# Softmax attention with stabilized exponentials: four heads at a time instead of one

## The edit

A group of four heads over a block of 512 queries takes the place of the unit, and 64 tiles of either kind make a group, worked on in 32 steps of two. The four strips of the accumulator are now the four heads, each summed in place over all 16 key tiles, so VectorE's addition of strips is gone; the fold, the copy of the accumulator, the turn of the maxima's rows and the division come once for four heads. A PV quad is one key tile of four heads; two quads are issued together in every fourth step, and 12 tiles of probabilities are kept in place of 8. Maxima and jobs share a ring of four banks. Maxima run 80 tiles ahead of the scores; 80 are computed before the first score. The maxima's rows reach the query stacks by eight transfers a group, from a copy that ScalarE makes, and GpSimd's copy is gone. The values of node 1 are projected within the bodies, where a serial break stood between node 0 and node 1.

```diff
+HEADS = 4
+GROUP = 16 * HEADS
+STEPS = GROUP // 2
+LEAD = GROUP + 16
+STACKS = 3
 M_ROW = 32
...
+RING = (3, 4, 5, 7)
+SCORE_BANKS = 3
+KEPT = 12
...
+def score_of(quad):
+    return quad % 2, quad // 2
...
+def maximum_of(j):
+    head, r = divmod(j, 16)
+    return head, r % 4, 1 - r // 4 % 2, r // 8
...
+        for i in range(self.groups):
+            if first + i not in (0, ROT_GROUP):
+                self.jobs[i, 3] = ("fold", node, b)
+            if not (self.last_of_kind and i == self.groups - 1):
+                self.jobs[i, 27] = ("rows", node, b)
+        if kind == "nas":
+            self.nas_jobs()
+        else:
+            self.rot_jobs()
+    def nas_jobs(self):
+        c, b = self.node, self.b
+        self.block_before = (c, b - 1) if b else (c - 1, NBLK - 1)
+        self.block_after = (c, b + 1) if b + 1 < NBLK else (c + 1, 0)
+        if self.block_before[0] >= 0:
+            self.jobs[0, 7] = ("turn",) + self.block_before
+            self.jobs[0, 13] = ("out",) + self.block_before
+        if self.block_after[0] < NODES:
+            self.jobs[0, 5] = ("q1",) + self.block_after
+            self.jobs[0, 9] = ("q2",) + self.block_after
+        if c + 1 < NODES:
+            self.jobs[0, 11] = ("k1", c + 1, b)
+            self.jobs[0, 15] = ("k2", c + 1, b)
+        if (c, b) == (1, 0):
+            self.jobs[0, 17] = ("v1", 1, NBLK - 1)
+            self.jobs[0, 21] = ("v2", 1, NBLK - 1)
+        if c == 0 and b or 1 <= c < NODES - 1:
+            self.jobs[1, 9] = ("v1", c + 1, b - (c == 0))
+            self.jobs[1, 15] = ("v2", c + 1, b - (c == 0))
+    def rot_jobs(self):
+        if self.b:
+            self.jobs[0, 7] = ("turn", 0, self.b - 1)
+            self.jobs[0, 13] = ("out", 0, self.b - 1)
+        if self.b + 1 < NBLK:
+            self.jobs[1, 5] = ("q1", 0, self.b + 1)
...
+                    ahead = GROUP * (x.first + i) + 2 * s + LEAD
+                    for k in range(2):
+                        if ahead + k < end_of(x.first):
+                            ring.append(ahead + k)
+                        if k == 0 and (i, s) in x.jobs:
+                            job(x, (i, s))
...
+        def send_max_rows(group):
+            sp.wait_ge(S["job_read_act"], ENDS[rows_jobs(group)][1])
+            for h in range(HEADS):
+                at = slot_at(group, h)
+                for row in (M_ROW, HALF + M_ROW):
+                    load(qst[row:row + M_ROWS, at:at + BLK].bitcast(F32), max_rows[STRIP * h:STRIP * h + M_ROWS, :],
+                         "max_rows_in")
...
-        def rows_high(job, slot):
-            at = slice(slot * BLK, (slot + 1) * BLK)
-            pool.wait_ge(S["misc_free"], job + 1)
-            pool.tensor_tensor(qst[HALF + M_ROW:HALF + M_ROW + M_ROWS, at], qst[M_ROW:M_ROW + M_ROWS, at].bitcast(F32),
-                               zeros[M_ROW:M_ROW + M_ROWS, 0:1].to_broadcast([M_ROWS, BLK]), ALU.add) \
-                .then_inc(S["rows_high"], 1)
...
-        def rows_copy(job, slot):
-            act.wait_ge(S["misc_full"], job + 1)
-            act.activation(qst[M_ROW:M_ROW + M_ROWS, slot * BLK:(slot + 1) * BLK], misc[M_ROW:M_ROW + M_ROWS, :],
-                           ACT.Copy) \
-                .then_inc(S["misc_free"], 1)
+        def rows_copy(job, group):
+            act.wait_ge(S["job_full"], job + 1)
+            need(act, S["max_rows_in"], 16 * 2 * HEADS * group)
+            act.activation(max_rows[0:P - STRIP + M_ROWS, :], job_bank(job)[0:P - STRIP + M_ROWS, :], ACT.Copy) \
+                .then_inc(S["job_read_act"], 1)
...
+                        act.wait_ge(S["st_ready"], n + 1)
+                        if n % 4 == 0:
+                            need(act, S["pv_done"], (n - KEPT) // 4 + 1)
+                        act.activation(probs[:, n % KEPT, :], ps[:, n % SCORE_BANKS, :], ACT.Exp,
+                                       scale=float(dims[kind]) ** -0.5).then_inc(S["exp_done"], 1)
+                        if k:
+                            continue
+                        if s == 1 and g not in (0, ROT_GROUP):
+                            acc_copy(g - 1)
...
+        def start_turn(n):
+            if n < len(RING):
+                return
+            before = TURNS[n - len(RING)]
+            if before < 0:
+                wait_read(pe, -1 - before)
+            else:
+                pe.wait_ge(S["tile_done"], before + 1)
...
+        def fold(g, job):
+            pe.wait_ge(S["acc_copied"], g + 1)
+            bank = start_job(job)
             for t in range(QT):
-                last = pe.transpose(misc[:, t * P:(t + 1) * P], o_part[:, i, t * P:(t + 1) * P], ident[:, :])
-            last.then_inc(S["misc_full"], 1)
-        def turn(units, job):
-            pe.wait_ge(S["heads_normed"], units)
...
+        def rows_job(g, job):
+            pe.wait_ge(S["maxparts_ready"], g + 1)
+            bank = start_job(job)
             for t in range(QT):
-                last = pe.matmul(misc[M_ROW:M_ROW + M_ROWS, t * P:(t + 1) * P], max_parts[:, i, t, :], ident_b[:, :],
-                                 start=True, stop=True)
-            last.then_inc(S["misc_full"], 1)
-        def max_tile(kind, u, i, slot, key_slot):
-            q_tile, half, m = MAX_TILE[i]
-            need(pe, S["tile_done"], 16 * u + i - TAKEN[i] + 1)
...
+        def score_tile(kind, n):
+            g, i = divmod(n, GROUP)
+            quad, head = divmod(i, HEADS)
+            half, at = score_of(quad)
+            need(pe, S["exp_done"], n - SCORE_BANKS + 1)
+            rows_at = slice(HALF * half, HALF * half + K_ROWS[kind])
+            k0, q0 = key_slot(g, head) * SLOT + at * P, slot_at(g, head)
+            pe.matmul(ps[:, n % SCORE_BANKS, :], kst[rows_at, k0:k0 + P], qst[rows_at, q0:q0 + BLK],
+                      start=True, stop=True).then_inc(S["st_ready"], 1)
+        def pv_quad(kind, n):
+            g, quad = divmod(n, 16)
+            pe.wait_ge(S["exp_done"], 4 * n + 4)
+            if quad == 0:
+                pe.wait_ge(S["acc_cleared"], 1)
+                need(pe, S["acc_copied"], g)
+            t = tokens_of(quad)
+            for h in range(HEADS):
+                if kind == "nas":
+                    value = v_nas[:, g // (2 * NBLK) % 2, t, g % 2 * HEADS + h, :]
+                else:
+                    value = v_16[:, t, (g - ROT_GROUP) % 4 * HEADS + h, :]
+                last = pe.matmul(acc[STRIP * h:STRIP * h + VW, :], value, probs[:, (4 * n + h) % KEPT, :],
+                                 start=(quad == 0), stop=(quad == 15), skip_group_check=True)
+            last.then_inc(S["pv_done"], 1)
...
+                for s in range(STEPS):
+                    n = GROUP * g + 2 * s
+                    ahead = n + LEAD
+                    if s == 0:
+                        pe.wait_ge(S["max_rows_in"], 16 * 2 * HEADS * (g + 1))
...
+                    score_tile(kind, n)
+                    if ahead < end_of(g):
+                        max_tile(ahead)
+                    if s % 4 == 1 and (s > 1 or g not in (0, ROT_GROUP)):
+                        pv_quad(kind, n // 4 - 2)
+                        pv_quad(kind, n // 4 - 1)
...
+                    score_tile(kind, n + 1)
+                    if ahead < end_of(g):
+                        max_tile(ahead + 1)
...
+        def fold_recip(kind, g, job):
+            dve.wait_ge(S["job_full"], job + 1)
+            before = [end for n, end in ENDS.items() if n < job and end[0] == "dve"]
+            if before:
+                dve.wait_ge(S["job_read_dve"], before[-1][1])
+            dve.reciprocal(recips, heads_of_bank(job)[:, :, :, dims[kind]]).then_inc(S["heads_recip"], 1)
...
+            first = (g - ROT_GROUP * (kind == "rot")) % (heads_of[kind] // HEADS) * HEADS
+            dve.wait_ge(S["heads_recip"], g + 1)
+            dve.tensor_tensor(o_tok[:, :, first * d:(first + HEADS) * d].rearrange("p t (h d) -> p t h d", d=d),
+                              heads_of_bank(job)[:, :, :, 0:d],
+                              recips.unsqueeze(3).to_broadcast([P, QT, HEADS, d]), ALU.mult) \
+                .then_inc(S["job_read_dve"], 1)
```

More of the change, by code:

```diff
@@ L50 @@
 ROT_HEADS, ROT_DIM = 16, 8
+VW = NAS_DIM + 1
 EXPERTS, RANK, FF = 8, 4, 512
@@ L90, in node_col, with tokens_of @@
     return slot_of(node) * N + blk * BLK
[L95 to L110, removed]
+def score_of(quad):
+    return quad % 2, quad // 2
+def tokens_of(quad):
+    half, c = score_of(quad)
     return QT * (c // 2) + 2 * half + c % 2
-def maxima_of(s):
-    return (1, 8 + 2 * s) if s < 4 else (2, 2 * s - 8)
+def maximum_of(j):
+    head, r = divmod(j, 16)
+    return head, r % 4, 1 - r // 4 % 2, r // 8
@@ L119 @@
 class Body:
[L126 to L130, removed]
-        self.jobs = {}
[L132 to L192, removed]
+    def __init__(self, kind, node, b, first):
+        self.kind, self.node, self.b, self.first = kind, node, b, first
```

(171 more changed lines are left out.)

655 lines of the change are left out of this document (254 added, 401 removed).

## The program it belongs to

```python
def _mha(q, k, v, wq, wk, wv, wo):          # node c of six (second layer)
    qh, kh, vh = (q @ wq), (k @ wk), (v @ wv)   # each in 8 heads of 16
    scores = einsum('bqhd,bkhd->bhqk', qh, kh) / sqrt(dh)
    attn = softmax(scores, axis=-1)
    return einsum('bhqk,bkhd->bqhd', attn, vh) @ wo
...
nodes[c] = act_w[c] * o + q                 # q of a node comes from the node before
```

## Baseline

| | |
|---|---|
| median of three runs | 3624.7 us (3583.32 to 3655.97) |
| profiled execution: own time | 3615.55 us |
| profiled execution: span | 3613.6 us |
| mean granted TensorE clock | 0.932 |
| PE, busy share of the span | 93% |
| DVE | 83% |
| ACT | 73% |
| POOL | 16% |

### One profiled run, no edit

The page is one execution under the profiler, slowest core; times in us unless marked ns, Lnnn a source line. Parts: engine busy times, 40 slices in busy tenths (PEclk is TensorE's granted clock), DMA queues, the critical chain, the costliest instruction groups (busy, mean ns, idle before and its releaser), DMA issues.

```text
span 3613.6 us, 58546 instructions
## 1 busy us (share of the span) xinstructions
PE 3368.9 (93%) x20656; PEld 1443.6 (40%) x20656; DVE 2994.8 (83%) x5910; ACT 2644.2 (73%) x4923; POOL 566.4 (16%) x1426
## 2 busy tenths in 40 slices
PE   7968999999999999999999999999946999999996
PEld 3533444444444434444444444444422344444434
DVE  4247999799999999999999999999965799999974
ACT  2325888788888888888888888888823688888872
POOL 3401111111111111111111111111100111111110
PEclk7567999999999999999999999999975799999997
DMA  0024121122122222122122211111022000000000
GB/s 21 1 44 74 35 38 36 30 41 38 34 41 45 41 41 41 40 37 36 36 36 41 42 32 40 28 27 27 12 61 63 19 14 14 20 14 20 14 1 12
DMA packets 100919, 116.40 MB, mean 32 GB/s; under 512 B 22899, under 2 KB 61811, under 8 KB 100374
## 3 DMA queue, kind: packets, MB, share of 16 engines
q1 hardware_dynamic: 100630, 112.66, 15.9%
HBM read 82.20 MB, written 30.41 MB: 31 GB/s over the span
## 4 chain that ended last, share of the span: by engine, by line
PE 81%; ACT 9%; DVE 6%; issue 2%; DMA 1%; SPq 1%; POOL 0%; DVEq 0%; POOLq 0%; ACTq 0%
PE ps L1223 27%; PE ps L1206 26%; PE ps L1113 9%; ACT big L906 7%; PE ps L1071 4%; PE ps L1083 4%; DVE row_max L1513 2%; PE ps L1103 2%; PE ps L1007 2%; PE ps L995 1%; DVE parts L1561 1%; SPq L447 1%; ACT qst L810 1%; PE ps L1027 1%; ACT parts L821 1%
## 5 line engine op out<-in xcount | busy, mean ns | idle before, releaser
L1513 DVE TENSOR_REDUCE row_max<-ps 128x1 f32<-128x512 f32 x4096 | 2615.1, 682 | 280.2 <-PE ps L1113 241.1
L906 ACT ACTIVATE big<-ps 128x512 f32<-128x512 f32 x4096 | 2211.5, 601 | 514.2 <-PE ps L1223 503.7
L1113 PE MATMUL ps<-kst,qst 51*128 51x512 f32 (+1 forms) x4096 | 1568.5, 465 | 64.2 <-DMA kst<-parts_k 45.1
L1223 PE MATMUL ps<-qst,kst 51*128 51x512 f32 (+1 forms) x4096 | 1516.8, 452 | 52.6 <-ACT big L906 41.9
L1223 PEld LDWEIGHTS ps<-qst,kst 51*128 51x128 f32 (+1 forms) x4096 | 689.8, 187 | 1284.4 <-ACT big L906 1021.7
L1206 PE MATMUL ps<-big,vst 128*32 128x512 f32 x8192 | 1114.4, 616 | 2.2 <-ACT big L906 2.1
L1113 PEld LDWEIGHTS ps<-kst,qst 51*128 51x128 f32 (+1 forms) x4096 | 685.4, 188 | 147.3 <-DVE row_max L1513 74.1
L643 POOL TENSOR_TENSOR max_parts<-neg_max,zeros 128x4 bf16<-128x4 f32 x256 | 52.8, 206 | 2174.6 <-DVE neg_max L1518 2174.6
L699 POOL TENSOR_TENSOR qst<-qst,zeros 3x512 fp32r<-3x512 f32 x256 | 264.5, 1033 | 560.2 <-ACT qst L810 560.2
L1206 PEld LDWEIGHTS ps<-big,vst 128*32 128x32 f32 x8192 | 165.7, 108 | 307.6 <-issue 263.0
L810 ACT ACTIVATE qst<-ps 3x512 fp32r<-3x512 f32 x256 | 150.9, 589 | 85.7 <-PE ps L1103 77.7
(11 more groups left out here) (177 smaller groups left out, 1534.7 us busy)
## 6 DMA issues: line engine op xcount, KB each, us to landing
qst<-parts_q SPq DMA_DIRECT2D x288, 128.0 KB
kst<-parts_k SPq DMA_DIRECT2D x176, 128.0 KB, 4.8
parts_q<-parts SPq DMA_DIRECT2D x28, 512.0 KB, 2.8
parts_k<-parts SPq DMA_DIRECT2D x20, 512.0 KB, 2.8
qst<-parts_q SPq DMA_DIRECT2D x128, 64.0 KB
parts_k<-big SPq DMA_DIRECT2D x8, 512.0 KB, 7.2
qst<-nothing SPq DMA_DIRECT2D x128, 24.0 KB
w_q<-in_We SPq DMA_DIRECT2D x24, 64.0 KB, 1.8
```

The lines of the kernel that those rows point to most:

```text
L906: act.activation(probs[:, i % 8, :], ps[:, BANK[i], :], ACT.Exp, scale=float(dims[kind]) ** -0.5).then_inc(S["exp_done"], 1)
L1113: pe.matmul(ps[:, MAXES + BANK[i], :], qst[rows_at, q0:q0 + P], kst[rows_at, k0:k0 + BLK], start=True, stop=True).then_inc(S["tile_ready"], 1)
L1223: pe.matmul(ps[:, BANK[i], :], kst[rows_at, k0:k0 + P], qst[rows_at, q0:q0 + BLK], start=True, stop=True).then_inc(S["st_ready"], 1)
L1513: dve.tensor_reduce(row_max[:, par, at:at + 1], ps[:, MAXES + BANK[i], :], AX.X, ALU.max) \
```

## Forecast, written ahead of the run

TensorE was taken to bound the NAS bodies, VectorE nearly level as next floor. Minus 340 for heads, minus 30 for the break, plus 60 for primings and plus 60 for transfers gave minus 250 to 280: 3355 us, range 3220 to 3480.

## On the chip

The edit cost 11.4% of the run time.

The changed kernel takes 4007.9 us (median of four runs, 3997.8 to 4012.7); the kernel before takes 3604.0 us in the runs beside it (four, 3581.1 to 3656.0). The ratio is 1.114, 95% interval 1.104 to 1.124: slower by 11%. The profiled execution after took 3997.8 us with a span of 3995.9 us, at a mean granted clock of 0.863 where it was 0.932.

What follows compares the result with a forecast made beforehand.

Steps and rivals of the forecast that it cites:

- a chance of 0.03 for slower: Whole kernel: slower through a 14 us transfer chain that stalls TensorE at group starts and lowers the clock, 3750 us; chance 0.03.
- TensorE sets the pace, so what comes off TensorE comes off the time: NAS bodies: TensorE, busy 983 us of 1000, sets the pace at 12.2 us a head; VectorE follows with 906 us.
- the 0.5 us a head for folds: TensorE: folding takes four transposes a head, 0.66 us; one fold for four heads saves about 0.5 us a head.
- 10.8 and 10.4: NAS bodies after the change: TensorE's and VectorE's time per head in us, nearly meeting, with VectorE the next floor.
- the sum: Bodies: 1.4 us saved over 192 NAS heads and an estimated 1.1 over 64 rotary heads, together minus 340 us.
- 0.8 us a head for the quads' entries: TensorE's PV: pairing quads leaves two of four entries a head, saving 0.3 to 0.5 us each, 0.8 us a head.
- The transfers: Group starts: eight transfers of maxima's rows a group cause about 1 us of wait at 64 starts, plus 60 us.
- a 14 us chain of transfers: Group starts: the chain takes some 14 us, not 7, TensorE waits and the clock falls; 3750 us, slower, chance 0.03.
- The primings: Before the first scores: two primings of 80 maxima in place of 24 add 60 us net.
- The serial break after node 0: Between node 0 and node 1: the serial break goes, saving an estimated 30 us.

## Review

### Why the prediction was wrong

The kernel took 4008 us; 3355 was predicted, in a range up to 3480, with a chance of 0.03 for slower.

**The main cause.** Scores go from TensorE through three banks to ScalarE's exponentials, and a score tile waits for the exponential three tiles back. Three banks hold at most 1.5 us of ScalarE's work (0.50 us a tile); in the timeline ScalarE had 0.99 us left when two quads began. Whatever keeps TensorE from score tiles for longer makes ScalarE run dry, and TensorE in turn then waits for ScalarE. The change put three such blocks into the loop: two PV quads in a row (1.85 us to the next score tile, ScalarE dry for 1.39 us in eight tiles), jobs right behind the quads (a projection of 1.1 us more, ScalarE dry for 2.46 us), and the wait for the transfers of the maxima's rows (1.8 us a group). With all three out the kernel took 3486 us, 522 less than the changed kernel and 3.1% less than the kernel before, so four heads at a time and the shared ring did not by themselves make it slower. The two quads put back alone took it to 3811 us, 325 more; with single quads and the two other blocks left in it took 3907 us, 421 more. So the quads are enough for much of the loss, and so are the other two together; which of those two weighs more was not run. From the changed kernel, undoing the quads alone gave 100 us, the transfers' wait alone 122, the jobs' place alone 60, all three 522: they are not a sum. In the rotary bodies each alone gave back 13 us at most and all three 176, with a clock of 0.70 to 0.79 while any block was left and 0.91 with none; in the nodes' bodies they gave 86, 129 and 46 us, and all three 353.

**The step that failed first: "TensorE sets the pace, so what comes off TensorE comes off the time".** It was read from 983 us busy in 1000 (the 12.2 us a head that it starts from are the stretch divided by its heads; TensorE's own time was 12.0). But a matmul that the profile calls busy is not one that the next tile waits for. In the kernel before, an interval with a fold was 0.15 us longer than one without, not 0.66, and one with a projection 0.62 us, not 1.13: the jobs ran mostly in the shadow of other engines' work. That this is because each stood behind a score tile is borne out in part: moved back there alone, a projection in four matmuls fell from 2.15 to 0.57 us, a fold only from 2.05 to 1.9. Of the 0.5 us a head for folds at most 0.11 was there to be saved. The Trainium skill warns of this reading in "Trainium Kernel Development and Optimization", section Performance Expectations: matmul busy time tells little of how near a kernel is to its limit, as matmuls are pipelined. The runs here agree: with the three blocks out TensorE is busy 948 us of the same stretch for 983 before, and does more heads in it, 88 for 82. The work itself was forecast well: with the blocks out TensorE is busy 10.8 us a head and VectorE 10.5, as forecast (10.8 and 10.4). But a head of the nodes took 11.3 us even then, since four tiles without a job still leave ScalarE dry for 0.53 us. So 165 us came off the nodes' bodies where the sum had 269, and 38 off the rotary ones where it had 70.

**The second: 0.8 us a head for the quads' entries.** Two quads take 1.91 us where two single ones take 1.05 each, about 0.2 us in eight tiles, 0.4 a head. That gain is on TensorE; ScalarE is dry for 1.39 us with two quads and for 0.54 twice with single ones, so eight tiles take 5.41 us in place of 5.18 in the four-head kernel. Beside single quads the saving became a loss of 0.23 us in eight tiles; against the kernel before (5.52) the loop without jobs gained 0.11, 0.2 us a head and not 0.8.

**The transfers: plus 60, from 1 us of wait at 64 starts, with 0.41 us to issue one.** The mechanism was right, and the size was off: the eight take 5.47 us to issue, 0.68 each, and the wait of 1.8 us a start (115 us) is followed by a longer fold interval (1.05 us more). Turning the rows four steps earlier took 122 us off the kernel.

**The jobs were not in the sum.** That they moved from behind the step's second score tile to between its two tiles, and so right behind the quads, can be read by comparing the two kernels. Moved back alone it gave 60 us.

**The clock.** A fall was named, as the result of a 14 us chain of transfers; the chain in the timeline takes 8.2 us, from the turn of the maxima's rows to the end of the wait. The fall came all the same: in the rotary layer (3100 to 3300 us) the clock stood at 0.80 for 1.00 before, and at 0.78 still when the wait for the transfers was gone. In the timeline it swings between 1.00 (2.4 GHz) and 0.50 (1.2 GHz): it falls after score tiles that ScalarE paces and is back behind the two quads, which at the low clock take 3.12 to 3.61 us for 1.91, with ScalarE dry for 2.88 us. It was 1.00 (2800 to 3300 us) only with all three blocks out, and 0.81 again when the two quads alone were put back; the rotary bodies went from 728 to 879 us. How much of those 151 us is the clock and how much the loop at full clock was not measured apart; at the nodes' 0.23 us for eight tiles the loop without jobs would be some 29 us of them, an estimate. In "TensorE: Matmul & The Clock Gate", section "A second HAM failure mode: psum-queue depth-cycling", the Trainium skill tells of a kernel that cycles through banks of PSUM (the memory that TensorE writes its tiles to) and pauses briefly between groups of matmuls, whose clock swings between its two levels. This trace agrees as to the swing: with one quad at a time and the other blocks left in, the rotary layer ran 100 us at 0.95 and, 200 us later, 100 us at 0.57. That the pauses are the reason, the runs show only in so far as the swing went when the three blocks did.

**The primings, 80 maxima before the first score in place of 24: plus 60 net.** Nearly right: 69 us more pass before the two first scores, and with the three blocks out they still do (71 us).

**The serial break after node 0: minus 30.** Right in kind, too large: before, 16 us passed there between two score tiles, and the pause is gone in the changed kernel.

### What to carry to other kernels

Where a producer and a consumer pass tiles through a few banks, look at what the consumer has left to do when the producer turns to other work. That block, and the way from a new tile's start to its consumer (0.54 us here), should take no longer than that. Here it was 0.99 us, two tiles and not the three of the banks, and even a single quad (0.98 us) left ScalarE dry for 0.54 us. Making fewer, longer blocks of the other work saves the engine's time and can lose the loop's. Read what a job costs from the distance between two repeats of the loop with and without it, not from the job's own duration. When a change adds several such stretches, put them back one by one onto the kernel with all of them out: here one undone at a time showed 60 to 122 us each, and one put back showed 325.

### What the runs showed of the hardware

At 1.2 GHz a high busy share did not go with a rise of the clock: the kernel before itself begins its rotary layer so, 100 us at 0.50 with TensorE busy 99% of it, and later stands at 1.00 (windows view).

```profile
2750.00:2850.00 100.00, 99.30 (x382) 35.02 (x380) 59.30 (x106) 52.99 (x99) 12.55 (x28) 0.50 0.07 12
2900.00:3400.00 500.00, 488.75 (x3221) 207.30 (x3220) 467.52 (x890) 424.41 (x799) 86.52 (x224) 1.00 0.08 16
```

Transfers of 6 KB to three partitions took longer to issue, 0.68 us each, than the query transfers of 128 KB in the same queue (0.41 us; in the kernel before, three in 1.24 us).
